# A fused Mamba-style mixer and sparse FFN on one core: quantising steps placed four level masks later, gate weights split in two halves

## The chip, the cores and the metric

The kernel runs on 1 core of one Trainium2 chip. The metric is the device time of one execution in microseconds (us). Before the change three runs gave 1933.9, 1935.22 and 1935.48 us, median 1935.22 us. A core has TensorE (PE, matrix products into the eight banks of PSUM), VectorE (DVE), ScalarE (ACT), GpSimd (POOL) and SyncE (SP, which here starts all transfers but one). Each engine works through its own list of instructions in order; semaphores hold an instruction until another engine's is done.

## The reference

1024 tokens (32 sequences of 32) of 512 channels. Cut to what matters here:

```
# A. x is quantised; the channel-wise step and zero point are chosen by the level |x| falls in
gi  = sum(abs(x)[..., None] <= thresholds)          # 32 thresholds
d, zp = deltas[min(gi, 31)], zero_points[min(gi, 31)]
xq  = (clip(round(x / d) + zp, 0, 31) - zp) * d     # 0 where gi == 32
# B. state-space mixer on xq
gate, xBC, dt = split(xq @ in_proj_w.T)             # 8192 + 10240 + 128 columns
xBC = silu(causal_conv4(xBC) + conv_b)              # hs (8192), B (1024), C (1024)
y   = ssd(hs, A, B, C, D, dt)                       # per 32-token sequence, 128 heads of 64
g   = y * silu(gate);  g = g * rsqrt(mean(g*g over 1024 columns) + eps) * norm_w
x   = x + g @ out_w.T
# C. a linear layer with low-rank adapters, then a block-sparse FFN (the winner of each block of 32)
x   = x + ffn(linear(x, itok))
```

All products are f32 quality: each operand is split into a high part (rounded to the fp32r type) and a low part (the rest), and a product is three matmuls: high by high, low by high, high by low.

## The kernel before

**Stage A, the level lookup.** x is cut into 8 pieces: 4 blocks of 128 channels by 2 halves of 512 tokens. The table lookup is done by matmuls: for a piece, DVE makes eight level masks (`mask(i, g)`, L1079: 128 x 2048, x above a threshold, four channels a row), and PE multiplies each by a small table (`lookup(i, b)`, L514: 32 matmuls a mask, summed into four PSUM banks). Even pieces use banks X, G, T, Y, odd ones O0 to O3, so two pieces' lookups do not share banks. Then ACT copies the four banks out as 16-bit halves of step and zero point (`take_words`, L820 and L822), and DVE quantises in seven steps, each waiting for the one before (`quantise(i, step)`: step 0 is a reciprocal L1090, steps 1 to 6 are L1093 to L1103). ACT rounds the result to the high part xh (`take_high`, L805), DVE subtracts to get the low part xl (`take_low`, L1041). The tensors xq, dz (step and zero) and qq lie in the buffer of `acc`, so the profile prints all of them as `acc`. There are eight mask buffers, one for each g: mask(i, g) waits until lookup group g of piece i-1 has been multiplied.

What sets the order on DVE is a loop written by hand: for each piece the eight masks, and behind mask g of piece i one step of the quantising of piece i-1. DVE works in order, so a quantising step that waits holds the masks behind it.

**Stage B, the mixer.** The 8192 channels are 64 tiles of 128; 8 tiles make a group, and the whole is gone through for each half of the tokens: 16 groups of 8 tiles (steps s = 0 to 7), n = 8g + s counts them. Group 0 and group 8 are written out, the others are two loops. For step n PE computes the x projection (`project(pX, ...)`, 12 matmuls), turns the x of step n-1 (L571), computes the gate projection into pG (12 matmuls), for even s the decay sums (L597, L598), then the output products of step n-2 into O0 to O3 and the y products of step n-1 (L586, 16 matmuls). One weight tile of a step, `wraw`, has 512 columns for x and 512 for the gate. ACT rounds it to `wh` (L805, a step ahead) and POOL subtracts to get `wl_` (L438, one instruction of 1024 columns). Both projections come after one wait for that instruction. POOL also forms `m1h`, `m1l` for the decay sums (L423, ahead of wl_ at s = 0, 1, 3 and 5) and adds up squares in `gacc` (L450, L446); these stand in its list between the wl_ instructions. DVE does the causal convolution (L1190), the low part of the output weights `wol` (L1215), y and gate, and the low parts of g.

**Stage C** (linear layer and FFN) is not touched.

Of the kernel before, what the change touches and what calls it, by code (L numbers as in the profile page):

```python
# [19 lines left out]
F32 = mybir.dt.float32  # L20
# [52 lines left out]

PIECES = 8
XRING, MRING = 3, LG


def build(nc, x_rows, x_cols, th, deltas, zps, itok, w_raw, w_out, w_bc, w_dt, dt_bias, a_log,
          lora, lora_row, w2, b2, c1, c2, w1, w2t, out):
    with ExitStack() as ctx:  # L80
# [6 lines left out]
        def wait(eng, s, value):  # L87

            if not isinstance(value, int) or value > 0:
                eng.wait_ge(s, value)  # L90
# [208 lines left out]
        def _(sp):  # L299
# [45 lines left out]
            def group(g, half):  # L345
                if half == 2:
                    return
                d = g - half * GROUPS
                for s in range(SLOTS):
                    n = g * SLOTS + s  # L350
                    wait(sp, wl_done, n + 1)
                    sp.dma_start(wraw[:, s % 2, :], w_raw[d * SLOTS + s + AHEAD]).then_inc(raw_in[s % 2], 16)
                    wait(sp, y2_done, n - 1)
                    wait(sp, wol_done, n - 1)
                    r = (s + AHEAD) % RING
                    sp.dma_start(wo[:, r, :], w_out[d * SLOTS + s + AHEAD]).then_inc(wo_in[r], 16)
                    if s == 1:
                        sp.wait_ge(bc_act, 2 * (g + 1))
                        sp.wait_ge(wbl_done, g + 1)
                        sp.dma_start(wbc[:, :], w_bc[d + 1]).then_inc(wbc_in, 16)  # L360
                    if s % 2 == 0:

                        sp.wait_ge(sco_done, g * PAIRS + s // 2 + 1)
                        wait(sp, y_done, n)
                        for q in range(NB):
                            rows = slice(q * L, (q + 1) * L)
                            sp.dma_start(bd[rows, q, :], sco[rows, :]).then_inc(bd_in, 16)
# [22 lines left out]
        def _(pool):  # L390
# [24 lines left out]
            def group(g, half):  # L415
                def output_sums(s):

                    pool.wait_ge(grp_done, 2 * (g + 1))
                    if s == 0 and is_at(g, 0):
                        pool.wait_ge(const_dve, 1)  # L420
                    wait(pool, d_done, g * PAIRS + s // 2)
                    for m1, c in ((m1h, dah), (m1l, dal)):
                        nc.gpsimd.tensor_tensor(  # L423
                            m1[:, :, :, :], c[:, :, HEADS * s:HEADS * s + PH].bitcast(F32).unsqueeze(3)
                            .broadcast_to([P, HT, PH, L]),
                            since[:, :].unsqueeze(1).unsqueeze(1).broadcast_to([P, HT, PH, L]),
                            ALU.mult).then_inc(m1_done, 1)


                for s in range(SLOTS if half < 2 else 1):  # L430
                    n = g * SLOTS + s
                    if half < 2 and (s == 0 or (s % 2 and s < SLOTS - 1)):
                        output_sums(s and s + 1)
                    if half < 2:

                        b1 = (s + 1) % 2
                        pool.wait_ge(wh_done, n + 2)
                        nc.gpsimd.tensor_tensor(wl_[:, b1, :], wraw[:, b1, :], wh[:, b1, :].bitcast(F32),  # L438
                                                ALU.subtract).then_inc(wl_done, 1)
                    if s == 0 and is_at(g, 0):  # L440
                        continue
                    pool.wait_ge(gsq_done, n)
                    src = gsq[:, :]
                    if s == 1:
                        wait(pool, v_done, g)
                        nc.gpsimd.tensor_tensor(gacc[:, :], src, ones[:, 0:1].broadcast_to([P, HALF]),  # L446
                                                ALU.mult).then_inc(gacc_done, 1)
                    else:
                        pool.wait_ge(gacc_done, n - 1)
                        nc.gpsimd.tensor_tensor(gacc[:, :], gacc[:, :], src, ALU.add).then_inc(gacc_done, 1)  # L450
                    if s == 1 and not is_at(g, 0):
                        root(g)
                if half == 2:
                    root(g)
                if is_at(g, GROUPS):

                    pool.wait_ge(idx_done, 2)
                    pool.wait_ge(wll_done, 1)
                    for q in range(LQ):
                        nc.gpsimd.indirect_dma_start(  # L460
                            out=lg[:, q, :], out_offset=None, in_=lora,
                            in_offset=bass.IndirectOffsetOnAxis(ap=idx_at[:, q:q + 1], axis=0)).then_inc(lora_in, 16)
# [18 lines left out]
        def _(pe):  # L481
# [44 lines left out]
            def group(g, half):  # L526
# [7 lines left out]
                for s in range(SLOTS if half < 2 else 2):  # L534
# [13 lines left out]
                        project(pG, wbh[:, HID:2 * HID], wbl[:, HID:2 * HID], half).then_inc(bc_proj, 1)  # L548

                    def x_projection():  # L550
                        pe.wait_ge(wl_done, n + 1)
                        if s == 0:
                            pe.wait_ge(bc_conv, 2 * g + 1)
                        else:
                            pe.wait_ge(conv_done, n)
                        project(pX, wh[:, b0, 0:HID], wl_[:, b0, 0:HID], half).then_inc(x_proj, 1)

                    def gate_projection():
                        if s == 0:
                            pe.wait_ge(bc_conv, 2 * g + 2)  # L560
                        else:
                            pe.wait_ge(gate_done, n)
                        if s == 2:
                            wait(pe, var_read, g)
                        project(pG, wh[:, b0, HID:2 * HID], wl_[:, b0, HID:2 * HID], half).then_inc(g_proj, 1)

                    def turn_x():
# [234 lines left out]
        def _(act):  # L802
# [67 lines left out]
            def group(g, half):  # L870
                first = is_at(g, 0)
                new_half = first or is_at(g, GROUPS)
                for s in range(SLOTS if half < 2 else 1):
# [50 lines left out]
                    if own:  # L924
                        act.wait_ge(raw_in[(s + 1) % 2], 16 * (g * PAIRS + (s + 1) // 2 + 1))
                        wait(act, g_proj, n)
                        high_part(wh[:, (s + 1) % 2, :], wraw[:, (s + 1) % 2, :]).then_inc(wh_done, 1)
                    if own and s == SLOTS - 1:
                        act.wait_ge(wbc_in, 16 * (g + 2))
                        high_part(wbh[:, :], wbc[:, 0:2 * HID]).then_inc(wbh_done, 1)  # L930
# [99 lines left out]
        def _(dve):  # L1030
# [76 lines left out]
            def take_low(i):  # L1107
# [2 lines left out]
                dve.wait_ge(xh_done, i + 1)  # L1110
                low_part(xl[:, k, tok], qq[:, i % 2, :], xh[:, k, tok]).then_inc(xl_done, 1)

            for i in range(PIECES):
                for g in range(LG):
                    mask(i, g)
                    if i and g < LG - 1:
                        quantise(i - 1, g)
                if i > 1:
                    take_low(i - 2)
                if i == 3:  # L1120
                    dve.wait_ge(wdh_done, 1)
                    low_part(wdl[:, :], wdt[:, :], wdh[:, :]).then_inc(wdl_done, 1)
# [3 lines left out]
                if i == 5:  # L1126
                    dve.wait_ge(wh_done, 1)
                    low_part(wl_[:, 0, :], wraw[:, 0, :], wh[:, 0, :]).then_inc(wl_done, 1)
            for g in range(LG - 1):
                quantise(PIECES - 1, g)  # L1130
                if g == 0:
                    take_low(PIECES - 2)
            take_low(PIECES - 1)

            dve.wait_ge(small_in, 16 * (3 + LQ))
# [383 lines left out]
```

## Time and profile before

| | |
|---|---|
| median of three runs | 1935.22 us |
| the profiled execution, its own time | 1935.57 us |
| its span, first to last instruction | 1933.7 us |
| mean granted TensorE clock | 0.977 of full speed |
| PE busy | 1802.1 us, 93% |
| PE weight loads busy | 1406.0 us, 73% |
| DVE busy | 1398.5 us, 72% |
| ACT busy | 1022.6 us, 53% |
| POOL busy | 652.2 us, 34% |
| last lookup matmul of stage A issued | about 183 us from the start |
| last x projection of stage B | about 1666 us from the start |

The span is what the trace measures; the run's own time is 1.9 us longer. A busy share is over the whole span, and the stages differ, so it is the stretches in which an engine waits that count. "Idle before <- releaser" in a row is how long the engine had stood still before that instruction, and what released it. The granted clock is that of TensorE: 1.00 is 2.4 GHz and 0.50 is 1.2 GHz.

### The profile page before, as it was taken

The page shows a single profiled execution, that of the slowest core. Times are in us where ns is not written, and L with a number is a line of the kernel's source. Part 1 is how long each engine was busy: PE and PEld are TensorE (multiplying, and loading weights), DVE is VectorE, ACT ScalarE, POOL GpSimd, SP SyncE. Part 2 cuts the span into 40 slices and gives each one's busy share as a digit, 9 for nine tenths or more (in the row PEclk, how much of TensorE's full clock was granted, in tenths as well). Part 3 has the DMA queues.
Part 4 walks back from the last instruction along what each step waited for, and adds up shares of the span by engine and source line. Part 5 has one row for each costly group of instructions (what it writes and reads, how often), then busy time and mean ns, then how long its engine had stood idle before and what let it go on. Part 6 is the DMA issues. An engine that isn't in the chain of part 4 may idle for free.

```text
span 1933.7 us, 30807 instructions
## 1 busy us (share of the span) xinstructions
PE 1802.1 (93%) x11192; PEld 1406.0 (73%) x11192; DVE 1398.5 (72%) x1735; ACT 1022.6 (53%) x1451; POOL 652.2 (34%) x422
## 2 busy tenths in 40 slices
PE   5768699999999999999799999999999999898998
PEld 2334487777777878787677787777777777677887
DVE  6777667777777768686678686867777777658674
ACT  2221565656656666666466566565666666542111
POOL 0000244444434454444245444443444434400000
PEclk9888899999999999999899999999999999998999
DMA  6310332322222232222133322222322222231000
GB/s 158 70 40 6 132 99 84 97 82 82 87 76 93 73 107 87 93 87 76 47 102 117 108 87 76 87 86 80 105 78 93 87 76 87 64 118 44 11 11 17
DMA packets 63085, 155.11 MB, mean 80 GB/s; under 512 B 11024, under 2 KB 11280, under 8 KB 62784
## 3 DMA queue, kind: packets, MB, share of 16 engines
q1 hardware_dynamic: 62464, 152.41, 25.4%
q0 software_dynamic: 576, 2.10, 0.3%
q8 instruction: 29, 0.48, 0.1%
q14 instruction: 16, 0.13, 0.0%
HBM read 135.59 MB, written 2.10 MB: 71 GB/s over the span
## 4 chain that ended last, share of the span: by engine, by line
PE 70%; issue 15%; POOL 9%; DVE 4%; ACT 2%; DMA 0%; POOLq 0%; SPq 0%; ACTq 0%; DVEq 0%
PE ps_X L486 6%; PE ps_O L486 6%; PE ps_O L487 6%; PE ps_O L488 6%; PE ps_X L488 5%; PE ps_X L487 5%; PE ps_G L486 5%; PE ps_G L488 5%; PE ps_G L487 5%; POOL wl_ L438 5%; PE ps_Y L586 5%; PE ps_O L514 3%; PE ps_T L571 2%; POOL m1h L423 1%; PE ps_X L514 1%
## 5 line engine op out<-in xcount | busy, mean ns | idle before, releaser
L438 POOL TENSOR_TENSOR wl_<-wraw,wh 128x1024 fp32r<-128x1024 f32 x128 | 320.9, 2507 | 220.1 <-ACT wh L805 220.1
L1190 DVE SCALAR_TENSOR_TENSOR xc<-ps_X,wo,xc 128x496 f32<-128x496 f32 (+2 forms) x384 | 275.4, 717 | 95.8 <-ACT xc L918 86.2
L450 POOL TENSOR_TENSOR gacc<-gacc,gsq 128x512 f32<-128x512 f32 x112 | 148.6, 1327 | 512.9 <-ACT gsq L948 512.9
L1215 DVE SCALAR_TENSOR_TENSOR wol<-wo,woh 128x512 fp32r<-128x512 f32 x128 | 263.5, 2059 | 0.9 <-ACT woh L888 0.9
L486 PE MATMUL ps_X<-xh,wh 128*128 128x512 f32 x512 | 216.6, 423 | 31.1 <-POOL wl_ L438 27.0
L945 ACT ACTIVATE gh<-gg 128x512 fp32r<-128x512 f32 x128 | 80.8, 631 | 306.3 <-DVE gg L1210 306.3
L486 PE MATMUL ps_G<-xh,wh 128*128 128x512 f32 x512 | 210.7, 411 | 0.3 <-DVE xc L1190 0.3
L486 PE MATMUL ps_O<-woh,gh 128*128 128x512 f32 x512 | 201.6, 394 | 3.1 <-DVE acc L1233 2.9
L488 PE MATMUL ps_X<-xh,wl_ 128*128 128x512 f32 x512 | 204.3, 399 | 0.0
L487 PE MATMUL ps_X<-xl,wh 128*128 128x512 f32 x512 | 203.0, 396 | 0.0
L488 PE MATMUL ps_G<-xh,wl_ 128*128 128x512 f32 x512 | 200.7, 392 | 0.0
L487 PE MATMUL ps_O<-wol,gh 128*128 128x512 f32 x512 | 200.2, 391 | 0.0
L487 PE MATMUL ps_G<-xl,wh 128*128 128x512 f32 x512 | 199.5, 390 | 0.0
L488 PE MATMUL ps_O<-woh,gl 128*128 128x512 f32 x512 | 199.4, 389 | 0.0
L1041 DVE TENSOR_TENSOR gl<-gg,gh 128x512 fp32r<-128x512 f32 x128 | 104.9, 820 | 77.8 <-ACT gh L945 77.8
L423 POOL TENSOR_TENSOR m1h<-dah,since 128x512 fp32r<-128x512 f32 x64 | 74.9, 1171 | 242.3 <-DVE dal L1041 242.3
L486 PEld LDWEIGHTS ps_X<-xh,wh 128*128 128x128 f32 x512 | 97.5, 191 | 67.4 <-POOL wl_ L438 32.5
L1206 DVE SCALAR_TENSOR_TENSOR y<-xs,wo,ps_Y 128x512 f32<-128x512 f32 x128 | 95.2, 744 | 70.8 <-PE ps_Y L586 69.8
L586 PEld LDWEIGHTS ps_Y<-bd,xt 128*64 128x64 f32 x2048 | 109.2, 136 | 47.7 <-issue 44.9
L586 PE MATMUL ps_Y<-bd,xt 128*64 128x128 f32 x2048 | 140.1, 279 | 2.6 <-ACT xt L881 2.6
L805 ACT ACTIVATE wh<-wraw 128x1024 fp32r<-128x1024 f32 x129 | 136.2, 1056 | 0.0
L933 ACT ACTIVATE xs<-xc,wo 128x512 f32<-128x512 f32 x128 | 92.7, 724 | 79.8 <-DVE xc L1190 79.0
(290 smaller groups left out, 3730.3 us busy)
## 6 DMA issues: line engine op xcount, KB each, us to landing
wraw<-in_w_raw SPq DMA_DIRECT2D x130, 512.0 KB, 3.4
wo<-in_w_out SPq DMA_DIRECT2D x130, 259.5 KB, 3.5
bd<-sco SPq DMA_DIRECT2D x256, 64.0 KB, 2.0
wbc<-in_w_bc SPq DMA_DIRECT2D x17, 517.0 KB, 4.8
xr<-in_x_cols SPq DMA_DIRECT2D x32, 256.0 KB, 5.9
stage<-in_w SPq DMA_DIRECT2D x4, 896.0 KB, 5.1
stage<-in_w2t SPq DMA_DIRECT2D x4, 896.0 KB, 4.6
acc<-in_x_cols SPq DMA_DIRECT2D x8, 256.0 KB, 2.9
```

The lines of the kernel that those rows point to most:

```text
L423: nc.gpsimd.tensor_tensor(m1[:, :, :, :], c[:, :, HEADS * s:HEADS * s + PH].bitcast(F32).unsqueeze(3) .broadcast_to([P, HT, PH, L]), since ...
L438: nc.gpsimd.tensor_tensor(wl_[:, b1, :], wraw[:, b1, :], wh[:, b1, :].bitcast(F32), ALU.subtract).then_inc(wl_done, 1)
L450: nc.gpsimd.tensor_tensor(gacc[:, :], gacc[:, :], src, ALU.add).then_inc(gacc_done, 1)
L486: pe.matmul(dst, sh, mh, start=(start and i == 0), stop=False)
L487: pe.matmul(dst, sh, ml, start=False, stop=False)
L488: mm = pe.matmul(dst, sl, mh, start=False, stop=(stop and i == len(terms) - 1))
L586: mm = pe.matmul(pY[e * HP:(e + 1) * HP, j * P:(j + 1) * P], xt[:, b1, j, e * HP:(e + 1) * HP], bd[:, :, at:at + L], start=True, stop=True)
L805: return nc.scalar.activation(dst, src, ACT.Copy)
L1041: return nc.vector.tensor_tensor(dst, src, hi.bitcast(F32), ALU.subtract)
L1190: ins = nc.vector.scalar_tensor_tensor(out=d[:, :, k:], in0=src[:, :, :L - k], scalar=w[:, CK - 1 - k:CK - k], in1=d[:, :, k:], op0=ALU.mu ...
L1206: nc.vector.scalar_tensor_tensor(out=y2[:, :], in0=xs[:, b1, :], scalar=wo[:, (s - 1) % RING, P_D:P_D + 1], in1=pY[:, :], op0=ALU.mult, op ...
L1215: nc.vector.scalar_tensor_tensor(out=wol[:, b1, :], in0=wo[:, r1, 0:HID], scalar=wo[:, r1, P_NW:P_NW + 1], in1=woh[:, b1, :].bitcast(F32), ...
```

## The change

Two edits.

1. Stage A, DVE's list: `behind(i, g)` places the quantising steps four masks later. The reciprocal of piece i-1 came behind mask (i, 0); now it comes behind mask (i, 4). The last steps of a piece stand behind masks 0 to 2 of the piece after the next, and the low part of the piece before behind mask 3. What each instruction computes and waits for is the same.
2. Stage B: the 1024-column instruction that makes `wh` (ACT) and the one that makes `wl_` (POOL) become two of 512 columns each, the x half first. POOL's x half waits for ACT's x half alone. PE's x projection waits for POOL's x half, and the gate projection has a wait of its own for the gate half. The counts that others wait for are doubled to match.

```diff
+LATE = 4
...
-                    wait(sp, wl_done, n + 1)
+                    wait(sp, wl_done, 2 * n + 1)
...
-                        pool.wait_ge(wh_done, n + 2)
-                        nc.gpsimd.tensor_tensor(wl_[:, b1, :], wraw[:, b1, :], wh[:, b1, :].bitcast(F32),
-                                                ALU.subtract).then_inc(wl_done, 1)
+                        for part in range(2):
+                            cols = slice(part * HID, (part + 1) * HID)
+                            pool.wait_ge(wh_done, 2 * n + 2 + part)
+                            nc.gpsimd.tensor_tensor(wl_[:, b1, cols], wraw[:, b1, cols], wh[:, b1, cols].bitcast(F32),
+                                                    ALU.subtract).then_inc(wl_done, 1)
...
                     def x_projection():
-                        pe.wait_ge(wl_done, n + 1)
+                        pe.wait_ge(wl_done, 1 if first and s == 0 else 2 * n)
...
                             wait(pe, var_read, g)
+                        pe.wait_ge(wl_done, 2 * n + 1)
                         project(pG, wh[:, b0, HID:2 * HID], wl_[:, b0, HID:2 * HID], half).then_inc(g_proj, 1)
...
                         wait(act, g_proj, n)
-                        high_part(wh[:, (s + 1) % 2, :], wraw[:, (s + 1) % 2, :]).then_inc(wh_done, 1)
+                        for part in range(2):
+                            cols = slice(part * HID, (part + 1) * HID)
+                            high_part(wh[:, (s + 1) % 2, cols], wraw[:, (s + 1) % 2, cols]).then_inc(wh_done, 1)
...
+            def behind(i, g):
+
+                j, step = i - 1 - (g < LATE), (g - LATE) % LG
+                if j >= 0 and step < LG - 1:
+                    quantise(j, step)
+                elif j >= 1:
+                    take_low(j - 1)
+
             for i in range(PIECES):
                 for g in range(LG):
                     mask(i, g)
-                    if i and g < LG - 1:
-                        quantise(i - 1, g)
-                if i > 1:
-                    take_low(i - 2)
+                    behind(i, g)
...
-            for g in range(LG - 1):
-                quantise(PIECES - 1, g)
-                if g == 0:
-                    take_low(PIECES - 2)
+            for n in range(LG + LATE):
+                behind(PIECES + n // LG, n % LG)
             take_low(PIECES - 1)
```

DVE's list in stage A from the first mask on; `mk` is a mask, RECIPROCAL is step 0 of the quantising, the rows on `acc` behind it are its further steps. Before:

```order
L1079 TENSOR_SCALAR mk<-xr,thr 128x2048 [waits abs_done]
L1079 TENSOR_SCALAR mk<-xr,thr 128x2048 x7
L1079 TENSOR_SCALAR mk<-xr,thr 128x2048 [waits lookup_done,abs_done]
L1090 RECIPROCAL acc<-acc 128x512 [waits dz_done]
L1079 TENSOR_SCALAR mk<-xr,thr 128x2048 [waits lookup_done]
L1093 TENSOR_TENSOR acc<-acc 128x512 [waits xq_in0,quant_step]
```

Now (the lines are six further down in the file):

```order
L1085 TENSOR_SCALAR mk<-xr,thr 128x2048 [waits abs_done]
L1085 TENSOR_SCALAR mk<-xr,thr 128x2048 x7
L1085 TENSOR_SCALAR mk<-xr,thr 128x2048 [waits lookup_done,abs_done]
L1085 TENSOR_SCALAR mk<-xr,thr 128x2048 [waits lookup_done] x4
L1096 RECIPROCAL acc<-acc 128x512 [waits dz_done]
L1085 TENSOR_SCALAR mk<-xr,thr 128x2048 [waits lookup_done]
L1099 TENSOR_TENSOR acc<-acc 128x512 [waits xq_in0,quant_step]
```

The reciprocal, which waits for ACT's copies of piece 0 (`dz_done`), had one mask of piece 1 ahead of it and now has five.

POOL's list in a looped group of stage B, from the decay masks at s = 3 to the adding up at s = 4. Before:

```order
L423 TENSOR_TENSOR m1h<-dah,since 128x512 [waits d_done]
L423 TENSOR_TENSOR m1l<-dal,since 128x512
L437 REGISTER_ALU
L438 TENSOR_TENSOR wl_<-wraw,wh 128x1024 [waits wh_done]
L450 TENSOR_TENSOR gacc<-gacc,gsq 128x512 [waits gacc_done,gsq_done]
```

Now:

```order
L424 TENSOR_TENSOR m1h<-dah,since 128x512 [waits d_done]
L424 TENSOR_TENSOR m1l<-dal,since 128x512
L440 ISA
L441 TENSOR_TENSOR wl_<-wraw,wh 128x512 [waits wh_done]
L440 REGISTER_ALU
L441 TENSOR_TENSOR wl_<-wraw,wh 128x512 [waits wh_done]
L453 TENSOR_TENSOR gacc<-gacc,gsq 128x512 [waits gacc_done,gsq_done]
```

Nothing changes its place; the one instruction has become two, with a register instruction for the second wait.

## Rows read from the trace of the kernel before

**Rows 1.** Who waited for whom, PE: total us, times, longest us

```profile
PE ps_X L514 <- DVE mk L1079: 31.9, 4, 15.4
PE ps_X L486 <- POOL wl_ L438: 27.0, 19, 1.5
PE ps_O L514 <- DVE mk L1079: 22.0, 4, 5.5
```

**Rows 2.** PE over time, pieces 1 and 2 beginning: start us, us, instruction [idle before]

```profile
31.59 1.91 PE L514 MATMUL ps_O<-mk,look 128*32 128x512 bf16 x32
39.03 14.77 PE L514 MATMUL ps_O<-mk,look 128*32 128x512 bf16 x224 [5.53 <-DVE mk L1079]
```

**Rows 3.** The chain that ended last, stage A: start us, us, eight lookup matmuls

```profile
16.47 0.85 PE ps_G L514 x8
23.57 0.43 PE ps_G L514 x8
```

**Rows 4.** DVE over time, beginning of piece 1's interleaving

```profile
34.52 3.35 DVE L1090 RECIPROCAL acc<-acc 128x512 f32<-128x512 f32 x1 [9.68 <-ACT acc L822]
37.79 1.19 DVE L1079 TENSOR_SCALAR mk<-xr,thr 128x2048 bf16<-128x2048 f32 x1
38.90 0.68 DVE L1093 TENSOR_TENSOR acc<-acc 128x512 f32<-128x512 f32 x1
39.50 1.28 DVE L1079 TENSOR_SCALAR mk<-xr,thr 128x2048 bf16<-128x2048 f32 x1
40.69 0.42 DVE L1095 TENSOR_SCALAR acc<-acc 128x512 f32<-128x512 f32 x1
41.03 1.28 DVE L1079 TENSOR_SCALAR mk<-xr,thr 128x2048 bf16<-128x2048 f32 x1
```

**Rows 5.** Windows: stretch, its us, busy us (instructions) by engine, granted clock, DMA

```profile
core 0: us, PE busy (x) PEld busy (x) DVE busy (x) ACT busy (x) POOL busy (x), PEclk, DMA share, GB/s
56.50:163.35 106.85, 79.44 (x1280) 35.07 (x1280) 85.43 (x84) 26.42 (x34) 0.00 (x0) 0.87 0.18 42
160.73:183.12 22.39, 16.90 (x257) 7.00 (x250) 15.31 (x15) 3.05 (x6) 0.00 (x0) 0.85 0.00 0
```

**Rows 6.** The chain that ended last, DVE, end of stage A

```profile
189.04 0.63 DVE xl L1041
```

**Rows 7.** POOL over time, steps 3 and 4 of one group

```profile
520.31 2.81 POOL L438 TENSOR_TENSOR wl_<-wraw,wh 128x1024 fp32r<-128x1024 f32 x1
529.14 2.40 POOL L438 TENSOR_TENSOR wl_<-wraw,wh 128x1024 fp32r<-128x1024 f32 x1 [2.90 <-ACT wh L805]
```

**Rows 8.** PE over time, the same stretch

```profile
520.55 1.09 PE L586 MATMUL ps_Y<-bd,xt 128*64 128x128 f32 x16
523.18 0.50 PE L486 MATMUL ps_X<-xh,wh 128*128 128x512 f32 x1 [1.53 <-POOL wl_ L438]
523.52 0.40 PE L487 MATMUL ps_X<-xl,wh 128*128 128x512 f32 x1
526.40 0.48 PE L486 MATMUL ps_G<-xh,wh 128*128 128x512 f32 x1
```

**Rows 9.** The chain that ended last, one step later

```profile
532.62 1.02 PE ps_Y L586 x16
```

**Rows 10.** DVE over time, the same stretch

```profile
519.71 1.19 DVE L1215 SCALAR_TENSOR_TENSOR wol<-wo,woh 128x512 fp32r<-128x512 f32 x1
529.19 2.90 DVE L1215 SCALAR_TENSOR_TENSOR wol<-wo,woh 128x512 fp32r<-128x512 f32 x1
```

**Rows 11.** Source line L1215: duration ns min/median/max, first and last start

```profile
L1215 DVE SCALAR_TENSOR_TENSOR wol<-wo,woh x128: 740/2536/2905, 227.4 to 1677.2; 128x512 fp32r<-128x512 f32 x128
```

**Rows 12.** Groups of instructions, shapes apart: busy us, mean ns | idle before

```profile
L805 ACT ACTIVATE wh<-wraw 128x1024 fp32r<-128x1024 f32 x129 | 136.2, 1056 | 0.0
L945 ACT ACTIVATE gh<-gg 128x512 fp32r<-128x512 f32 x128 | 80.8, 631 | 306.3 <-DVE gg L1210 306.3
L446 POOL TENSOR_TENSOR gacc<-gsq,ones 128x512 f32<-128x512 f32 x16 | 16.7, 1042 | 57.6 <-ACT gsq L948 57.6
```

## The prediction

> **What bounds the kernel now.** I read the list of who waited for whom first, because PE is busy 93% of the span and only its stalls can be won. Three rows hold nearly all of them [rows 1]. The lookups of stage A waited 31.9 + 22.0 = 53.9 us for masks in 8 waits; the longest, 15.4 us, is the start of the kernel, which leaves 38.5 us in 7 waits, 5.5 us each. The x projections of stage B waited 27.0 us for wl_ in 19 waits, 1.42 us each.
>
> Next, stage A over time. A piece's lookup ends, PE does the first 32 matmuls of the next piece (31.59, 1.91 us), then stands still 5.53 us until 39.03 [rows 2]. DVE had been idle 9.68 us itself, until ACT's copies let the reciprocal start at 34.52 (it stands in front of mask 1); mask 1 follows at 37.79, 3.27 us later [rows 4]. So both engines stand still in turn: PE for the mask behind the reciprocal, the reciprocal for ACT's copies of the lookup. Neither is the bound of stage A, the order is. Piece 1's lookup ends at 39.03 + 14.77 = 53.8 [rows 2], piece 7's at about 183.1 (the second stretch of [rows 5] is piece 7 from lookup end to lookup end): (183.1 - 53.8)/6 = 21.55 us a piece.
>
> Third, a step of stage B. y products of 16 matmuls start at 520.55 and take 1.02 us where nothing is waited for [rows 8, 9], yet the next x projection starts at 523.18, 2.63 us later: 1.6 us too late. POOL's wl_ ran from 520.31 to 523.12 [rows 7]. This is the instruction for s = 4, and such a wait comes about once a group, 16 of the 19.
>
> **The change, edit 1.** I follow stage A. Eight lookup matmuls take 0.43 us at clock 1.00 and 0.85 us at 0.50 [rows 3], so a mask's 32 take 1.73 us at full clock and a piece 13.8 us. What DVE does for a piece: between 56.50 and 163.35, two reciprocals five pieces apart, it was busy 85.43 us [rows 5]. Three extra splits lie in there (wdl, wbl, wl_ of the first tile): by the start distance of 0.60 us for 512 columns (38.90 to 39.50, [rows 4]) and twice as long for the two of 1024, some 0.6 + 1.15 + 1.15 = 2.9 us. (85.43 - 2.9)/5 = 16.5 us. DVE needs more than PE, so with no order problem a piece takes 16.5 us.
>
> Is the order problem gone? Piece 1's masks 0 to 4 now stand in front of the reciprocal; they wait only for the lookup groups of piece 0, which are done by 31.6. PE starts piece 1 at 31.59 and has 5 x 1.73 = 8.6 us of work, up to 40.2. Meanwhile the reciprocal runs 34.52 to 37.79 as now and mask 5 ends at 39.0, in time. From there DVE sets the pace: a two-operand step and a mask take 1.80 us (37.79 + 1.10 to 39.50 + 1.20), a one-operand step and a mask 1.53 (39.50 + 1.20 to 41.03 + 1.20, [rows 4]), so mask (1, 7) ends at 39.0 + 1.8 + 1.5 = 42.3. Six pieces follow at 16.5 us, with the 2.9 us of extra splits, less the 0.6 us low part that piece 2 has not: mask (7, 7) ends at 42.3 + 99 + 2.9 - 0.6 = 143.6, and its 32 matmuls at 145.4. Before it was 183.1. For the reciprocal of each piece to be ready in time, the four banks must be out by the end of mask 4. The last mask of a piece is followed by 1.7 us of matmuls and about 2.9 us from the lookup's end to the reciprocal (31.6 to 34.5), 4.6 us; DVE has five masks, three steps and a low part to do in it, about 8 us. Slack some 3.5 us. ACT has only 26.42 us of work in 106.85 [rows 5]. SyncE's loads of xr and xq wait for masks or quantising steps of two or three pieces back, and the xq load is let go four masks later but is still more than a piece ahead.
>
> Gain so far 183.1 - 145.4 = 37.7 us. Behind the last lookup the chain of copies, reciprocal and seven steps is the same, but the low part of piece 6, 0.63 us [rows 6], stood in it and now lies beside ACT's last rounding: 0.6 more. Against it stands the clock. It is 0.85 to 0.87 over these pieces [rows 5]: after each stall the matmuls run at 1.2 GHz for some us. 13% of a 21.55 us piece short of full speed is some 2.8 us. PE will now stand still once a piece for 16.5 - 13.8 = 2.7 us. If it still loses 2.7 us per piece it needs 16.5 us, just covered by DVE, but it trails the masks, and up to 3.5 us of it show at the end. So edit 1 is worth 34.5 to 38.5 us; I take 37, nearer to the count without loss, since the stalls halve.
>
> **Edit 2.** In the row at 520.31 wl_ takes 2.81 us, elsewhere 2.40 [rows 7]; the 0.41 is where DVE's wol (519.71, 1.19 us) was under way [rows 10]. ACT is not late there: POOL starts straight behind m1l. A half costs 1.04 us by POOL's other 128 x 512 instruction [rows 12] and at most 1.20, half of 2.40. So the x half ends at 520.31 + 0.41 + 1.04 to 1.20 = 521.76 to 521.92 instead of 523.12: 1.20 to 1.36 us sooner. PE is ready at 521.6, so 0.2 to 0.3 us of wait stays. Sixteen times 1.28 = 20.5, and the other three waits (27.0 - 16 x 1.53 = 2.5 us) go nearly whole: 23 us. Both together give 20.5 + 2.5 = 23.
>
> The gate half must be there when the gate projection starts, 3.22 us behind the x projection (523.18 to 526.40) [rows 8]. It ends 1.2 us behind the x half, or 1.9 if wol gets in between (0.74 alone [rows 11]): hidden. What costs: ACT's two halves, 2 x 0.631 against 1.056 us [rows 12], 0.2 us a step, or 26 us of ACT time over the kernel; ACT is 53% busy and behind wh stands the activation for xs, which the transposes need only 2.8 us into the next x projection. PE gets one more wait in 128 gate projections and a register instruction in 112. With two waits the first matmul of an x projection takes 0.34 us against 0.23 in the middle (523.18 to 523.52, [rows 8]), and that hardly depends on the count of waits: I take 0, up to 0.1 x 112 = 11 us as the bound; below nothing is excluded, since a wait can't speed PE.
>
> The row at 529.19 shows wol taking 2.90 us beside wl_ (529.14 to 531.54), against 0.74 at best [rows 10, 11]. The Trainium skill, SBUF — State Buffer, the single rule, says that DVE and GpSimd hold their shared port pair as an exclusive lock for a whole instruction. The trace agrees: 531.54 + 0.55 is wol's end. By that rule the 0.41 us of delay stays in front of the x half, as I have it; if the two shared the port evenly only half of it would stay and the sum would gain 16 x 0.2 = 3 us. It also says that wol will now slip in between the halves, which makes wol some 1.2 us shorter and the gate half 0.7 later, and moves nothing on the path.
>
> **Sum.** 1935.57 (the profiled execution's own time; its span is 1933.7) - 37 - 23 = 1875.6. The median of the runs shown is 0.35 lower, 1935.22, so 1875.
>
> **Rivals.**
> Only stage A gains. At x(4) another wait could stand right behind wl_, or the two-part waits eat the gain (the 11 us above). For it: POOL's place in the chain is crowded. Against: conv and turned x were ready long before 521.6, and the looped groups have only this one wait. 1935.2 - 37 - 10 to 0 = 1888 to 1898.
> Only stage B gains, or stage A little. The masks don't get ahead because each waits for its buffer (`lookup_done` of the piece before), or the copies come so late that the reciprocal now holds masks 5 to 7 instead. For it: eight buffers, not more. Against: the 3.5 us of slack. If the stall only moved, stage A would give 5 to 15 us: 1897 to 1907.
> Slower: PE stays at 1.2 GHz in stage A. The stalls are shorter but PE then runs in step with DVE, a small gap at each mask, and its clock may never come back. Place: the 8 lookups. Price: at half clock a piece takes 32 x 0.85 = 27.2 us [rows 3], PE is the bound, the lookups, which begin at 15.4 (the longest wait of [rows 1]), end at 15.4 + 8 x 27.2 = 233 instead of 183: 50 us slower, less the 23 of edit 2: 1962. It decides once PE's piece passes 21.55 us, that is at a mean clock under about 0.64. Against: it is 0.85 now, with stalls twice as long, and it rose in the middle of each lookup.
> A page's rule points the same way: the Trainium skill, TensorE: Matmul & The Clock Gate, Part 1, says the slow clock is the default and activity releases it. The trace agrees, as the clock rises in every piece; with more of the stage active that speaks for less time at 1.2 GHz.
>
> **How the numbers follow.** Forecast, both edits: 82%, own range 1868 to 1886 (37 from 34.5 to 38.5, 23 from 14 to 28, where the upper end is all 27.0). Only stage A: 10%, 1888 to 1898. Little in stage A: 5%, 1897 to 1907. Slower: 2%, 1962. 1% for what I have not seen, on either side. The range 1866 to 1890 holds the forecast and the near end of the first rival. A difference of 0.2%, 4 us, is about what a measurement of this kernel tells from none. Faster 97%, same 1%, slower 2%.
>
> **What would show it.** Stage A: the last lookup matmul near 146 to 149 us instead of 183; PE's waits for masks, besides the first, from 38.5 to under 20 us; DVE almost without idle time between 40 and 143 us; each reciprocal without idle before it. Stage B: waits of ps_X for wl_ from 27.0 to 3 to 6 us; wl_ halves at 1.0 to 1.2 us; gate projections with no idle before them; wol's median from 2.5 to under 2 us. Wrong would be: a reciprocal with idle before it in each piece; a clock of under 0.8 in stage A; PE waiting for the gate half.

## The result

The changed kernel takes 1876.84 us, median of four runs (1874.96 to 1877.17), against 1935.35 us for the kernel before in four (1933.9 to 1935.7): ratio 0.970, 95% interval 0.968 to 0.971. Forecast were 1875 us and a range of 1866 to 1890. Its profiled execution has a span of 1873.1 us at a mean granted clock of 0.985; the busy time of PE is 1791.2 us, now 96% of the span.

Who waited for whom, PE, kernel after; total us, times, longest us. The rows of before are [rows 1]:

```profile
PE ps_X L517 <- DVE mk L1085: 19.4, 4, 15.5
PE ps_T L601 <- POOL m1l L424: 17.6, 2, 8.9
PE ps_O L517 <- DVE mk L1085: 8.0, 4, 2.5
PE ps_X L489 <- POOL wl_ L441: 6.4, 15, 0.4
```

The waits for masks went from 53.9 to 27.4 us, of which 15.5 is still the start of the kernel: 38.5 us in 7 waits became 11.9. The waits for wl_ went from 27.0 us in 19 to 6.4 in 15. The row of ps_T, a wait of some 9 us at the start of each half, was there before with the same size (17.5 us in 2) and is now the largest but one.

Stage A over time. PE, kernel after; columns as in [rows 2]:

```profile
31.95 13.99 PE L517 MATMUL ps_O<-mk,look 128*32 128x512 bf16 x256
106.27 5.94 PE L517 MATMUL ps_O<-mk,look 128*32 128x512 bf16 x76 [2.46 <-DVE mk L1085]
```

Piece 1's 256 matmuls now run as one block of 14.0 us where there were 32, a hole of 5.53 us and 224. In the later pieces PE catches up with DVE and waits, up to 2.5 us, for the mask behind the reciprocal, as at 106.27 (the reciprocal had started at 101.77).

DVE, kernel after, the first reciprocal; then its busy time from the second reciprocal to the seventh, five pieces (columns as in [rows 4] and [rows 5]):

```profile
34.92 3.35 DVE L1096 RECIPROCAL acc<-acc 128x512 f32<-128x512 f32 x1 [5.25 <-ACT acc L826]
38.19 1.19 DVE L1085 TENSOR_SCALAR mk<-xr,thr 128x2048 bf16<-128x2048 f32 x1
...
50.74:135.77 85.03, 75.45 (x1316) 34.88 (x1312) 85.03 (x85) 25.38 (x33) 0.00 (x0) 0.96 0.22 53
```

DVE is busy 85.03 of 85.03 us, with the three extra splits in it; five pieces took 106.85 us before with the same 85.4 us of DVE work. The clock in that stretch rose from 0.87 to 0.96.

Stage B. PE, POOL and the source lines of the two instructions, kernel after, the same step as in [rows 7] and [rows 8]:

```profile
477.77 1.09 PE L590 MATMUL ps_Y<-bd,xt 128*64 128x128 f32 x16
479.31 0.50 PE L489 MATMUL ps_X<-xh,wh 128*128 128x512 f32 x1 [0.44 <-POOL wl_ L441]
...
477.54 2.98 POOL L441 TENSOR_TENSOR wl_<-wraw,wh 128x512 fp32r<-128x512 f32 x2
...
L441 POOL TENSOR_TENSOR wl_<-wraw,wh x256: 1272/1300/1836, 180.4 to 1609.2; 128x512 fp32r<-128x512 f32 x128
L1224 DVE SCALAR_TENSOR_TENSOR wol<-wo,woh x128: 740/1359/1555, 189.1 to 1616.4; 128x512 fp32r<-128x512 f32 x128
```

From the y products to the x projection it is 1.54 us instead of 2.63. A half takes 1.30 us, so the two take 2.60 against 2.40 for the whole. In the looped groups the start of the small power instruction `r` on POOL comes every 89.55 us instead of every 90.81: 1.26 us a group. wol's median fell from 2.54 to 1.36 us, since it now gets in between the halves.

The gain of 60.6 us of span splits at two marks that both traces have. The first projection of stage B (ps_X from wbh) starts at 147.25 instead of 182.99: 35.7 us. The last gate matmul on wl_ starts at 1608.4 instead of 1669.2, 60.8 us; so stage B gave 25.1, and stage C nothing (264.7 us behind that mark, 264.5 before). The waits for wl_ that are gone make up 20.6 of the 25.1.

### The profile page after: what moved, and what is told of

Same layout as the page of the kernel before. It is cut to its first block, busy times and chain, and to the rows that moved or that the text cites. A ratio compares the mean times of both kernels' runs of the same rounds, so it can differ in the third digit from the quotient of the medians.

```text
span 1873.1 us, 31337 instructions
## 1 busy us (share of the span) xinstructions
PE 1791.2 (96%) x11192; PEld 1405.2 (75%) x11192; DVE 1307.0 (70%) x1735; ACT 1034.5 (55%) x1579; POOL 705.8 (38%) x550
## 4 chain that ended last, share of the span: by engine, by line
PE 68%; issue 15%; DVE 8%; POOL 7%; ACT 1%; DMA 0%; POOLq 0%; SPq 0%; ACTq 0%; DVEq 0%
PE ps_X L489 6%; PE ps_O L489 6%; PE ps_O L490 6%; PE ps_O L491 6%; PE ps_X L491 5%; PE ps_X L490 5%; PE ps_G L489 5%; PE ps_G L491 5%; PE ps_G L490 5%; PE ps_Y L590 5%; POOL wl_ L441 3%; DVE mk L1085 2%; PE ps_T L575 2%; DVE acc L1096 1%; POOL m1h L424 1%
## 5 line engine op out<-in xcount | busy, mean ns | idle before, releaser
L441 POOL TENSOR_TENSOR wl_<-wraw,wh 128x512 fp32r<-128x512 f32 x256 | 374.8, 1484 | 160.1 <-ACT wh L809 160.1
L1215 DVE SCALAR_TENSOR_TENSOR y<-xs,wo,ps_Y 128x512 f32<-128x512 f32 x128 | 95.2, 744 | 93.9 <-PE ps_Y L590 93.9
L1224 DVE SCALAR_TENSOR_TENSOR wol<-wo,woh 128x512 fp32r<-128x512 f32 x128 | 150.7, 1177 | 0.9 <-ACT woh L892 0.9
L809 ACT ACTIVATE wh<-wraw 128x512 fp32r<-128x512 f32 (+1 forms) x257 | 148.0, 629 | 0.0
```

Source lines behind the costliest of these rows:

```text
L441: nc.gpsimd.tensor_tensor(wl_[:, b1, cols], wraw[:, b1, cols], wh[:, b1, cols].bitcast(F32), ALU.subtract).then_inc(wl_done, 1)
L809: return nc.scalar.activation(dst, src, ACT.Copy)
L1215: nc.vector.scalar_tensor_tensor(out=y2[:, :], in0=xs[:, b1, :], scalar=wo[:, (s - 1) % RING, P_D:P_D + 1], in1=pY[:, :], op0=ALU.mult, op ...
L1224: nc.vector.scalar_tensor_tensor(out=wol[:, b1, :], in0=wo[:, r1, 0:HID], scalar=wo[:, r1, P_NW:P_NW + 1], in1=woh[:, b1, :].bitcast(F32), ...
```

## Experiments

All times are medians; each kernel was run beside the kernel before, whose medians were 1935.05 to 1935.56 us.

| kernel | us | ratio to before (95%) |
|---|---|---|
| both edits | 1876.8 | 0.970 (0.968 to 0.971) |
| edit 1 alone | 1897.7 | 0.980 (0.978 to 0.982) |
| edit 2 alone | 1916.0 | 0.990 (0.988 to 0.992) |
| both, steps two masks later | 1883.1 | 0.972 (0.970 to 0.974) |
| both, steps one mask later | 1899.8 | 0.981 (0.979 to 0.982) |
| both, ACT's part whole | 1877.5 | 0.971 (0.969 to 0.972) |
| both, wl_ ahead of the decay masks | 1869.2 | 0.967 (0.965 to 0.969) |
| edit 1, wl_ whole but ahead of them | 1880.5 | 0.972 (0.971 to 0.974) |
| both, xl on POOL | 1874.7 | 0.969 (0.967 to 0.971) |
| wl_ ahead, xl on POOL beside the reciprocal | 1867.2 | 0.965 (0.964 to 0.966) |
| the same, and the three extra splits there | 1867.5, again 1861.7 | 0.963 (0.961 to 0.965), 0.963 (0.961 to 0.964) |

### Each edit alone

Edit 1 alone, against both edits (cut: the waits on PE and ACT's part go back in the same way):

```diff
-                    wait(sp, wl_done, 2 * n + 1)
+                    wait(sp, wl_done, n + 1)
...
-                        for part in range(2):
-                            cols = slice(part * HID, (part + 1) * HID)
-                            pool.wait_ge(wh_done, 2 * n + 2 + part)
-                            nc.gpsimd.tensor_tensor(wl_[:, b1, cols], wraw[:, b1, cols], wh[:, b1, cols].bitcast(F32),
-                                                    ALU.subtract).then_inc(wl_done, 1)
+                        pool.wait_ge(wh_done, n + 2)
+                        nc.gpsimd.tensor_tensor(wl_[:, b1, :], wraw[:, b1, :], wh[:, b1, :].bitcast(F32),
+                                                ALU.subtract).then_inc(wl_done, 1)
```

> Edit 1 alone: the quantising steps four masks later, the weights as before in one instruction of 1024 columns each. My theory, that the two edits work in different stages and add up: the last lookup of stage A about 147 us as with both, PE's waits for wl_ back at 27 us in 19, time 1935.35 - 36 = 1899 us (1897 to 1902). Rival, that part of the gain of edit 1 comes from elsewhere, for instance that the shorter stage A changes where TensorE's clock is low in group 0: the difference to both edits would be under 20 us, 1888 to 1895.

Edit 2 alone, against both edits:

```diff
-                    behind(i, g)
+                    if i and g < LG - 1:
+                        quantise(i - 1, g)
+                if i > 1:
+                    take_low(i - 2)
```

> Edit 2 alone: the weights in halves, the quantising steps as before. My theory: stage A ends at 183 us as before, waits of PE for wl_ about 6 us in 15, time 1935.35 - 24.5 = 1911 us (1908 to 1913), so that the two single gains sum to the 58.5 us of both within 2. Rival, that 4 us of stage B's 24.6 came with edit 1 (the waits for wl_ fell only from 27.0 to 6.4, 20.6 us): 1914 to 1916.

Measured: 1897.7 us (37.9 less than before) and 1916.0 (19.6 less). The sum, 57.5, is 1 us short of the 58.5 of both, so the edits add up, as far as the steps of 4 us below let one tell. PE waited 26.5 us for wl_ in the first and 53.5 us for masks in the second, as before. The second missed its number, 1911, and met the rival's; but the rival's reason, that edit 1 gives some of stage B's gain, is not borne out. The looped groups of edit 2 alone take the same 89.55 us as with both edits, and those of edit 1 alone 90.80. What differs is the pass over group 8: 111.66 us between two `r` instructions in edit 2 alone, 107.60 in the profile with both. The granted clock differs there. That pass, the same 546 matmuls, first with both edits, then with edit 2 alone (columns as in [rows 5]):

```profile
819.16:926.76 107.60, 97.47 (x546) 78.14 (x545) 70.76 (x94) 63.21 (x95) 43.33 (x35) 0.95 0.24 75
```

```profile
853.82:965.48 111.66, 101.90 (x546) 82.17 (x545) 70.79 (x94) 63.30 (x95) 43.36 (x35) 0.91 0.23 71
```

The source of that stretch is also the same in the two kernels of the next section, and there the pass took 107.31 us at clock 0.95 (steps one mask later) and 111.69 at 0.91 (two masks). So the 4 us go with the clock in that stretch, not with edit 1. They may still have to do with edit 2: of the ten profiled kernels that have the split, seven took 111.2 to 111.8 us there at 0.91 and three 107.3 to 107.6 at 0.95, while the three without it (110.06 before, with its waits for wl_) ran at 0.94 to 0.95. Whether the split invites the lower clock is open. Nor does this settle the whole miss: the profiled execution of edit 2 alone is the fastest of its four, 1913.6 us, and what the others did at group 8 is not on record.

Edit 1 alone also shows what bounds stage A. Its window over the same five pieces, against 85.03 us at clock 0.96 with both edits:

```profile
49.10:134.10 85.00, 72.64 (x1316) 33.47 (x1312) 85.00 (x85) 25.42 (x33) 0.00 (x0) 1.00 0.22 53
```

At full clock and at 0.96 the five pieces take the same time: it is DVE's.

### How many masks later

```diff
-LATE = 4
+LATE = 2
```

> Both edits, but the quantising steps two masks later instead of four. My theory: PE starves behind the reciprocal when the masks made ahead of it run out. From the lookup's end to the first mask behind the reciprocal it is 2.9 + 3.27 + 1.2 = 7.4 us, and each mask ahead gives PE 1.73 us, so a piece takes the larger of DVE's 16.5 us and 13.8 + 7.4 - 1.73 x (LATE + 1) plus the loss by the clock (0 to 2.8). For LATE = 2 that is 16.0 to 18.8: 0 to 14 us slower than with four, my value 4 us, 1881 us. Rival, that four masks are needed because the copies out of PSUM must be done before the reciprocal comes up, or DVE itself idles: DVE idle before each reciprocal of 1 us or more, and over 10 us slower.

> Both edits, with the quantising steps one mask later. By the same formula a piece takes 13.8 + 7.4 - 3.5 = 17.7 us plus 0 to 2.8 of clock loss, 1.2 to 4 us more than DVE's 16.5: times 7 pieces 8 to 28 us slower than four masks, my value 18, 1895 us, with PE waits for masks of some 4 us in each piece. The rival that the place of the reciprocal alone matters, one mask each being worth a quarter of the 36 us, gives 27 us slower, 1904, and for two masks 18 slower.

Measured: 1883.1 us for two, 1899.8 for one; 6.3 and 22.9 us slower than four, against 4 and 18 from the formula and 18 and 27 from even shares. These times hold the steps of 4 us at group 8 as well, so stage A is better read from its own mark in the profiled executions:

| masks later | first projection of stage B starts at, us | pass over group 8, us |
|---|---|---|
| none (edit 2 alone) | 181.03 | 111.66 |
| one | 172.68 | 107.31 |
| two | 151.16 | 111.69 |
| four (both edits) | 147.25 | 107.60 |

The first mask brings 8.4 us, the second 21.5, the third and fourth together 3.9. The formula's shape holds: the second mask does most of it. For two masks its 4 us is met (3.9). For one mask the mark is 25.4 us later than with four, where the formula said 18 and the even shares 27; it is near the upper end of the bounds given, 8 to 28, since the reciprocals are 20.4 us apart, the 17.7 of the formula and nearly all of the 2.8 us allowed for the clock, which was 0.83 over those pieces. In the other kernels with four masks later whose DVE list in stage A is the same, this mark lies at 144.0 to 144.5, so both differences may be up to 3 us larger.

Waits, first for one mask later, PE and DVE up to the end of stage A, then for two:

```profile
PE ps_X L517 <- DVE mk L1085: 26.5, 4, 15.2
PE ps_O L517 <- DVE mk L1085: 15.2, 4, 3.8
...
DVE acc L1096 <- ACT acc L826: 34.2, 8, 7.7
```

```profile
PE ps_X L517 <- DVE mk L1085: 22.8, 6, 14.9
PE ps_O L517 <- DVE mk L1085: 8.7, 4, 2.4
...
DVE acc L1096 <- ACT acc L826: 10.0, 3, 6.9
```

With one mask the reciprocal waits for ACT's copies in all 8 pieces and reciprocals come every 20.4 us; with two it waits in pieces 0 to 2 and from there on they come at DVE's pace. With four only piece 0's waits, 5.2 us. (It waits in every version, and so does the last one, behind which no masks stand.) So two things had to go: PE's hunger behind the reciprocal, as I had said, and DVE's own wait for the copies, which I had called the rival; they are two sides of one loop.

### What of edit 2 does the work

ACT's part undone:

```diff
-                        for part in range(2):
-                            cols = slice(part * HID, (part + 1) * HID)
-                            high_part(wh[:, (s + 1) % 2, cols], wraw[:, (s + 1) % 2, cols]).then_inc(wh_done, 1)
+                        high_part(wh[:, (s + 1) % 2, :], wraw[:, (s + 1) % 2, :]).then_inc(wh_done, 1)
```

> Both edits, but ACT rounds the 1024 columns in one instruction again; POOL's two halves both wait for it, PE's two waits stay. My theory: at the step where PE waits POOL comes to wl_ later than ACT has finished anyway, so nothing is lost: looped groups stay at 89.55 us, total within 2 us of 1876.8. Rival, ACT's early half is what lets the x half start: groups back near 90.0 to 90.8 us, 1884 to 1897.

1877.5 us, no difference; looped groups 89.73 us instead of 89.55. The 0.18 us a group are all that ACT's half brings; at the step PE waits for, POOL is not ready for it.

The order on POOL turned round at odd steps:

```diff
-                    if half < 2 and (s == 0 or (s % 2 and s < SLOTS - 1)):
-                        output_sums(s and s + 1)
+                    if half < 2 and s == 0:
+                        output_sums(0)
...
                            nc.gpsimd.tensor_tensor(wl_[:, b1, cols], wraw[:, b1, cols], wh[:, b1, cols].bitcast(F32),
                                                    ALU.subtract).then_inc(wl_done, 1)
+                    if half < 2 and s % 2 and s < SLOTS - 1:
+                        output_sums(s + 1)
```

> Both edits, and at odd steps POOL does the two halves of wl_ ahead of the decay masks m1h and m1l instead of behind them. My theory: PE's last 0.5 us a group is POOL's queue, so it goes: PE waits for wl_ from 6.4 to under 1 us, groups 89.0 to 89.1 us, total 1869 (1867 to 1871). Rival, that ACT's wh or the decay masks (for the decay sums 6 us into the step) are as late: no gain or slower, 1876 to 1885, with waits of ps_T for m1l.

> Edit 1 and, in place of edit 2, only that other order on POOL: wl_ in one instruction of 1024 columns ahead of m1h and m1l at odd steps. My theory: POOL can start at ACT's end, 519.6 in the times of the kernel before, and ends with the 0.41 us of wol's lock at 522.4 instead of 523.1: 0.7 us a group back, groups 90.1 us, total 1897.7 - 11 = 1887. Rival, the lock falls otherwise and the whole 2.4 us comes in time (521.6): groups 89.1, total 1870, so that the split would not have been needed.

1869.2 us, as forecast: groups of 89.06 us, and PE's list of waits has no row for wl_ left in the looped groups. The largest rows of that kernel:

```profile
PE ps_X L519 <- DVE mk L1087: 21.7, 6, 15.0
PE ps_T L603 <- POOL m1l L424: 17.2, 2, 8.9
PE ps_O L519 <- DVE mk L1087: 8.0, 4, 2.5
PE ps_X L688 <- DVE acc L1244: 4.1, 1, 4.1
PE ps_X L491 <- DVE xc L1201: 3.7, 1, 3.7
```

The same order with wl_ in one instruction gives 1880.5 us, better than the 1887 I expected. Source line of that instruction, and PE's wait for it:

```profile
L439 POOL TENSOR_TENSOR wl_<-wraw,wh x128: 2351/2401/2412, 177.7 to 1611.4; 128x1024 fp32r<-128x1024 f32 x128
...
PE ps_X L489 <- POOL wl_ L439: 9.6, 18, 1.1
```

Its longest is 2.41 us, where the one PE waited for took 2.81 [rows 7]: started sooner, it comes just ahead of wol (476.84 against 476.89 in one group) and is never held. PE's wait at s = 4 is then 0.43 us, the same as with the split. So of the 20.8 us that edit 2 adds to edit 1, 17.1 are to be had by an exchange in POOL's order, without the split. Both together give 28.4.

### POOL beside DVE in stage A

The low parts of x go from DVE's list to POOL's. First all eight, at any time, in the kernel with both edits. Then, in the kernel with wl_ ahead of the decay masks (1869.2 us), those of pieces 0 to 5, each let go by the end of mask 4, so that it runs beside the reciprocal behind that mask. The second, cut:

```diff
+            for i in range(2, PIECES):
+                k, tok = piece(i - 2)
+                pool.wait_ge(xh_done, i - 1)
+                pool.wait_ge(mask_done, LG * i + 5)
+                pool_low(xl[:, k, tok], qq[:, i % 2, :], xh[:, k, tok]).then_inc(xl_done, 1)
```

> Both edits, with the eight low parts xl of stage A (0.60 us each on DVE) done by POOL, which is idle there. By DVE's work alone a piece would take 15.9 us instead of 16.5: 4 us faster, 1873. Rival, by the lock on the shared port: each POOL instruction of some 1.3 us holds back the mask or step that DVE is at (as wol was held for all of wl_), so DVE loses 1.3 for 0.6 won: pieces 17.1 us, 5 us slower, 1882, with one mask a piece at about 2.4 us instead of 1.2. I hold the second more likely.

> [...] My theory, that a mask and a POOL instruction exclude each other and the reciprocal excludes nobody: all six gain 0.60 us, pieces of 15.83 us, no mask over 1.3 us; 3.6 us faster, 1865.6 (1864 to 1867.5). Rival, that POOL slows the reciprocal or its neighbour too: no gain, 1869 or more.

Untimed: 1874.7 us, between the two theories, and the trace shows both at work. DVE and POOL of that kernel:

```profile
63.19 2.49 DVE L1091 TENSOR_SCALAR mk<-xr,thr 128x2048 bf16<-128x2048 f32 x2
65.58 3.35 DVE L1102 RECIPROCAL acc<-acc 128x512 f32<-128x512 f32 x1
79.59 3.52 DVE L1091 TENSOR_SCALAR mk<-xr,thr 128x2048 bf16<-128x2048 f32 x2
...
64.77 2.03 POOL L415 TENSOR_TENSOR xl<-acc,xh 128x512 fp32r<-128x512 f32 x1 [13.44 <-ACT xh L815]
80.58 1.45 POOL L415 TENSOR_TENSOR xl<-acc,xh 128x512 fp32r<-128x512 f32 x1 [13.78 <-ACT xh L815]
```

At 64.77 a mask was under way; POOL took 2.03 us instead of 1.28, held until 65.58, and then ran beside the reciprocal at no cost to it: that piece took 15.81 us. At 80.58 POOL got in between two masks and the second was held: two masks in 3.52 us instead of 2.48, a piece 1.0 us longer. Timed, five of the seven gaps between reciprocals are 0.60 us shorter, and they come 15.82 us apart where nothing else is on DVE. That is 3.1 us from the first reciprocal to the last (110.45 against 113.52), not 3.6: the sixth low part stood behind the last mask, where DVE waits for ACT anyway. The time, 1867.2 us, is 2.0 below the kernel it was built on (1867.5 was my upper end); in the two profiled executions the first reciprocal itself came 1.3 us later, at 34.78 against 33.45. No mask was over 1.30 us.

Last, the three extra splits were put into the same windows, behind the low parts:

```diff
+                if i == 2:
+                    pool.wait_ge(wdh_done, 1)
+                    pool_low(wdl[:, :], wdt[:, :], wdh[:, :]).then_inc(wdl_done, 1)
+                if i in (3, 4):
+                    cols = slice((i - 3) * HID, (i - 2) * HID)
+                    pool.wait_ge(wbh_done, 1)
+                    ins = pool_low(wbl[:, cols], wbc[:, cols], wbh[:, cols])
```

> As before, and the three extra splits (wdl in one instruction, wbl and the first wl_ in two halves each) follow the low parts in five of these windows. They leave DVE, 0.60 + 1.15 + 1.15 = 2.9 us, and two POOL instructions of 1.3 us fit beside a reciprocal of 3.3. My theory: pieces of 15.83 us throughout, the last lookup 2.9 us sooner, 1862.7 us (1861 to 1865). Rival, that PE becomes the bound: 13.8 us a piece plus the low clock's loss, which was up to 2 us with each stretch of 1.2 GHz; then 1 to 2 us of the 2.9 are lost.

> The same kernel again. Its five times fell on two levels, 1859.6 and 1867.7 us, and the profiled execution (1867.5) shows the 1.2 GHz clock in two stretches more near the end of stage B and in stage C than the kernel without the three moved splits. My theory, that the 8 us between the levels is TensorE's clock and not the kernel's order: the levels come again, and a profile of an execution near 1860 us has looped groups of the same 89.04 us and pieces of the same 15.82, but fewer stretches at 1.2 GHz. Rival, that the first five were chance: one level, 1862 to 1866.

Up to the seventh the reciprocals are 15.82 us apart, two POOL instructions beside each of five, and the first projection of stage B starts at 138.97 us. From the first reciprocal to the last it is 107.56 us, the 2.9 us less that were forecast, so PE did not become the bound. DVE and POOL of that kernel:

```profile
63.45 2.47 DVE L1111 TENSOR_SCALAR mk<-xr,thr 128x2048 bf16<-128x2048 f32 x2
65.84 3.34 DVE L1122 RECIPROCAL acc<-acc 128x512 f32<-128x512 f32 x1
...
66.06 1.27 POOL L413 TENSOR_TENSOR xl<-acc,xh 128x512 fp32r<-128x512 f32 x1 [13.26 <-DVE mk L1111]
67.30 1.27 POOL L413 TENSOR_TENSOR wbl<-wbc,wbh 128x512 fp32r<-128x512 f32 x1
```

Of ten runs five lie from 1859.48 to 1861.70 us and five from 1865.46 to 1868.05. The median of all ten is 1863.6 us, 3.7% below the kernel before and the fastest here. The two levels came again. Both profiled executions fell on the upper one. Between the last two `r` instructions of stage B, first the kernel with the low parts alone, then with the splits:

```profile
1546.61:1616.61 70.00, 66.72 (x383) 52.88 (x381) 45.18 (x58) 43.56 (x68) 32.10 (x25) 1.00 0.21 68
```

```profile
1542.57:1614.97 72.40, 69.29 (x383) 55.14 (x381) 45.26 (x58) 43.59 (x68) 32.10 (x26) 0.95 0.21 65
```

The clock is lower for the same matmuls, and from the last gate matmul to the end it is 268.5 us instead of 264.9. That accounts for some 4 of the 8 us between the levels; in both profiled executions the pass over group 8 was also the long one, 111.2 us. The mean granted clock of each run points the same way: 0.985 to 0.988 in the five lower, 0.982 to 0.984 in the five upper. Since no execution of the lower level was profiled, that the clock makes the whole difference is likely and not shown.

## Why the prediction was right

**Edit 1, 37 us forecast, 35.7 by the marks, 39.0 by the same mark in the profile of edit 1 alone, 37.9 in its runs.** The count by hand said 145.4 us for the end of the lookups; the next instruction started at 147.25, and at 143.98 with edit 1 alone. Both began at different times: measured from the first reciprocal they are 112.3 and 110.7 us, the hand count 110.9. DVE's 16.5 us a piece was 16.43 (50.74 to 67.17). The slack of 3.5 us in front of the reciprocal was there: it never waited after piece 0. The low clock's loss at the end, up to 3.5 us, was 1.6.

**Edit 2, 23 us forecast, 25.1 by the marks; 20.0 by the same marks with edit 2 alone, where group 8 took 4 us more; 20.8 between the runs of edit 1 alone and of both.** The place was right: of the 19 waits fifteen are left, one in each group but the first, each cut by 1.1 us and not 1.28, and the other four are gone. The term that was mis-sized is POOL's half: 1.04 to 1.20 us were taken from its other 128 x 512 instruction and from half of 2.40, and it takes 1.30. The other instruction was the wrong one to read: it multiplies one tensor by a broadcast operand. POOL's sum of two whole tensors, as the subtraction reads them, stood in the trace of before with the right size:

```profile
L450 POOL TENSOR_TENSOR gacc<-gacc,gsq x112: 1271/1294/1697, 243.7 to 1680.6; 128x512 f32<-128x512 f32 x112
```

The two lengths, 2.40 us for 1024 and 1.30 for 512, give 2.15 ns an element and 0.20 us that each instruction pays again. (The Trainium skill, GPSIMD Engine Reference, Elementwise — side-by-side cycle accounting, states about 2.6 cycles an element for two inputs; at the 1.2 GHz of its specifications that gives an estimate of 2.17 ns, and the trace agrees with 2.15.) With the 0.41 us of wol the x half ends at 477.54 + 1.71 = 479.25, and PE starts at 479.31. The wait left is 0.44 us, where I had 0.2 to 0.3. The x half costs more than half the whole; the split is not free. The waits I had hoped would nearly all go left 6.4 us, a little over the 3 to 6 named.

**What was costed at nothing.** The extra wait and the register instruction on PE: looped groups became 1.26 us shorter and the wait in them 1.1, so the bound of 11 us was not touched; the first matmul of a gate projection takes 0.32 us with the extra wait as without it. ACT's second instruction: 627 ns each against 1056, as forecast, and no effect on the time. The gate half: no gate projection waited for it.

**What was luck.** The sum forecast 60 us and 58.5 came. Each part is known only to some 3 or 4 us, since the clock at group 8 and at the end of stage B moves a run by that much; that the time fell within 2 us of 1875 says little more than that both parts have the right size.

**The rivals.** Only stage A gains: refused by edit 2 alone, 19.6 us. Little in stage A: refused by edit 1 alone. Slower by a clock that stays low: refused, it was 0.96 to 1.00 in place of 0.87. The exclusive lock was confirmed in a way I had not planned, by the masks in stage A; by the Trainium skill, SBUF — State Buffer, the single rule, the loser is blocked for the whole instruction, and the trace of 79.59 and 64.77 shows that in both directions.

## What to carry to other kernels

When a fast engine starves although the engine that feeds it also stands still, look for one waiting instruction in an in-order list with independent work queued behind it, and count how many pieces of that work must stand in front of it: from the last event to the first fed instruction, divided by what each piece feeds. Before splitting an instruction so that its first part comes sooner, look at what stands ahead of it in its own queue and when that is due; an exchange gave most of what the split gave. And place GpSimd work beside VectorE instructions that don't contend with it; here that was the reciprocal. When two kernels differ by a few tenths of a percent, compare them by marks in their traces, stage by stage, before reading the difference of their times.

## What the runs showed of the hardware

- A DVE mask (tensor and scalar, f32 to bf16, 2048 elements in 1.20 us) and a POOL instruction on two SBUF tensors exclude each other for the whole instruction, whichever came first: the mask was held 1.0 us, POOL 0.75 us. DVE's reciprocal of 512 elements (3.27 us) and POOL run side by side, with 1.27 us for POOL and 3.34 for DVE.
- POOL's subtraction of two tensors took 2.40 us for 1024 elements and 1.30 for 512, its sum of two tensors 1.29 for 512, while a multiplication by a broadcast operand took 1.04 for 512.
- The same 546 matmuls around group 8 took 107.60 us at a mean granted clock of 0.95 in one kernel and 111.66 at 0.91 in another; the same 383 at the end of stage B took 70.00 us at 1.00 and 72.40 at 0.95.
